# Half of the low parts of the turned probabilities moved from POOL to VectorE in an attention and feed-forward layer

**Profiler page.** One profiled execution on the slowest core, in us unless ns is written; L12 is line 12 of the kernel. 1 busy time (PEld: TensorE's weight loads), 2 busy tenths in 40 slices (PEclk: granted clock), 3 DMA queues, 4 the chain that ended last, 5 costly groups with the idle time before them and its releaser, 6 DMA issues.

```text
span 1086.0 us, 15832 instructions
## 1 busy us (share of the span) xinstructions
PE 1053.4 (97%) x5078; PEld 891.1 (82%) x5078; DVE 760.5 (70%) x2125; ACT 449.0 (41%) x1066; POOL 416.7 (38%) x304
## 2 busy tenths in 40 slices
PE   7799999999999999999999998989999999999997
PEld 6588888888888888888888887868887888788885
DVE  6888777777777777777778888775664355445656
ACT  4555554554555555545544444332322222222220
POOL 6685355363355344345436324450242022213101
PEclk9899999999999999999999999999999999999999
DMA  7866654555644555554453343411021011011022
GB/s 252 248 199 193 218 165 141 181 168 158 177 151 146 166 175 175 170 160 151 130 177 116 122 121 117 148 57 40 1 78 39 0 48 48 19 35 42 10 77 77
DMA packets 72306, 132.95 MB, mean 122 GB/s; under 512 B 7728, under 2 KB 40496, under 8 KB 72240
## 3 DMA queue, kind: packets, MB, share of 16 engines
q1 hardware_dynamic: 65328, 119.57, 35.6%
q10 hardware_dynamic: 6912, 12.59, 3.9%
HBM read 85.98 MB, written 46.14 MB: 122 GB/s over the span
## 4 chain that ended last, share of the span: by engine, by line
PE 87%; DVE 6%; DMA 2%; ACT 2%; issue 2%; POOL 1%; SPq 0%; POOLq 0%; DVEq 0%; ACTq 0%
PE ps L1107 65%; PE ps L1333 10%; PE ps L1142 10%; DVE probs L870 1%; POOL raw L525 1%; ACT probs L651 1%; DMA fraw<-in_w_down 1%; PE ps L1215 1%; DVE turned L881 1%; PE ps L1281 1%; DVE stats L764 0%; PE ps L1185 0%; DVE resid L785 0%; DVE probs L917 0%; DMA resid<-in_x_t 0%
## 5 line engine op out<-in xcount | busy, mean ns | idle before, releaser
L501 POOL TENSOR_TENSOR pt_lo<-pt_lo,pt_hi 128x512 fp32r<-128x512 f32 (+1 forms) x128 | 199.8, 1582 | 356.5 <-ACT pt_hi L604 356.5
L651 ACT ACTIVATE probs<-probs,negmax 128x128 f32<-128x128 f32 (+3 forms) x256 | 140.9, 552 | 233.7 <-DVE negmax L922 233.7
L525 POOL TENSOR_SCALAR raw<-fraw,nthr 128x512 f32<-128x512 f32 x48 | 79.1, 1657 | 208.1 <-DMA fraw<-in_w_gate 133.3
L1107 PE MATMUL ps<-xt_hi,wa_lo 128*128 128x512 f32 x384 | 150.2, 391 | 0.0
L1107 PE MATMUL ps<-xt_lo,wa_hi 128*128 128x512 f32 x384 | 150.1, 391 | 0.0
L1107 PE MATMUL ps<-xt_hi,wa_hi 128*128 128x512 f32 x384 | 149.9, 390 | 0.0
L881 DVE STREAM_TRANSPOSE turned<-probs 128x256 f32<-128x256 f32 (+1 forms) x384 | 136.0, 380 | 2.2
L917 DVE CUSTOM_DVE_ANT_0 probs<-ps,mask 128x256 f32<-128x256 f32 (+2 forms) x192 | 105.0, 552 | 3.7 <-PE ps L1107 1.0
L870 DVE TENSOR_SCALAR probs<-probs,rinv 128x128 f32<-128x128 f32 (+3 forms) x256 | 107.2, 440 | 0.0
L1107 PE MATMUL ps<-wd_hi,mid_hi 128*128 128x512 f32 x256 | 102.1, 399 | 0.8 <-DVE resid L761 0.8
L1107 PE MATMUL ps<-kt,qt_hi 128*128 128x256 f32 (+2 forms) x384 | 102.1, 355 | 0.0
(11 more groups left out here) (134 smaller groups left out, 2326.8 us busy)
## 6 DMA issues: line engine op xcount, KB each, us to landing
aside<-turned SPq DMA_DIRECT2D x64, 640.0 KB, 3.0
pt_lo<-aside SPq DMA_DIRECT2D x256, 160.0 KB, 3.1
resid<-in_x_t SPq DMA_DIRECT2D x16, 256.0 KB, 6.0
raw<-in_w_q SPq DMA_DIRECT2D x16, 256.0 KB, 4.5
fraw<-in_w_up ACTq DMA_DIRECT2D x16, 256.0 KB, 4.4
raw<-in_w_dense SPq DMA_DIRECT2D x16, 256.0 KB, 4.3
resid<-in_x SPq DMA_DIRECT2D x4, 1024.0 KB, 7.8
fraw<-in_w_gate ACTq DMA_DIRECT2D x16, 256.0 KB, 2.7
```

Source lines behind the costliest of these rows:

```text
L501: nc.gpsimd.tensor_tensor(to, to.bitcast(F32), in_quarters(pt_hi[:, :], lo, hi).bitcast(F32), ALU.subtract).then_inc(pt_split, 1)
L525: nc.gpsimd.tensor_scalar(below[m % len(below)], fraw[:, m % FRAW, :], nthr[:, which:which + 1], None, ALU.is_lt).then_inc(below_done, 1)
L651: nc.scalar.activation(t, t, ACT.Exp, bias=negmax[:, n % 2, i:i + 1], scale=SCALE, accum_out=rowsum[:, n % 2, i:i + 1]).then_inc(exp_done, 1)
L1107: last = mm(bank_ap, w, v, start=n == 0, stop=n == len(terms) - 1)
```

**Starting point.**

- median of 3 runs: 1088.3 us (1088.27 to 1090.53)
- profiled execution: 1087.92 us, span 1086.0 us
- TensorE matmul (PE) busy: 1053.4 us, 97%
- VectorE (DVE) busy: 760.5 us, 70%
- ScalarE (ACT) busy: 449.0 us, 41%
- GpSimd (POOL) busy: 416.7 us, 38%
- mean granted clock of TensorE, share of full speed: 0.991

**Task.**

```python
def attention(x, w_q, w_kv, w_dense):            # x: 4 x 512 x 512, 16 heads in 4 groups, 128 wide
    q = einsum('bsh,he->bse', x, w_q)            # 4 groups x 4 heads x 128
    k, v = split(einsum('bsh,he->bse', x, w_kv)) # one k and one v for a group
    scores = where(causal, einsum('bqgpd,bkgd->bgqpk', q, k) * SCALE, -inf)
    probs = softmax(scores)
    ctx = einsum('bgqpk,bkgd->bqgpd', probs, v)
    return einsum('bse,eh->bsh', ctx, w_dense)

def ffn(x, W_up, W_gate, W_down):                # 2048 hidden units, weights ternary: -s, 0, s
    return einsum('bse,de->bsd', silu(x @ t(W_up).T) * (x @ t(W_gate).T), t(W_down))

x = layernorm(x + attention(x, w_q, w_kv, w_dense))
x = layernorm(x + ffn(x, W_up, W_gate, W_down))
```

**Patch.** For every head the low part of key tile 0 (128x512) is made by VectorE. Key tiles 1 to 3 (128x768) stay with POOL. VectorE does it for head n - 1 in slot n, after mid_lo and ahead of v_lo, and after the loop for head 63. TensorE waits for the two parts on a semaphore each.

```diff
-        pt_split = sem("pt_split")
+        pt_split = [sem(f"pt_split{half}") for half in range(len(HALVES))]
...
-            pool.sem_inc(pt_split, START)
+            pool.sem_inc(pt_split[1], START)
...
             def pt_low(head, par):
 
-                for half, (lo, hi) in enumerate(HALVES):
-                    pool.wait_ge(pt_hi_done, START + head * 2 + half + 1)
-                    to = in_quarters(pt_lo[:, par, :], lo, hi)
-                    nc.gpsimd.tensor_tensor(to, to.bitcast(F32), in_quarters(pt_hi[:, :], lo, hi).bitcast(F32),
-                                            ALU.subtract).then_inc(pt_split, 1)
+                lo, hi = HALVES[1]
+                pool.wait_ge(pt_hi_done, START + head * 2 + 2)
+                to = in_quarters(pt_lo[:, par, :], lo, hi)
+                nc.gpsimd.tensor_tensor(to, to.bitcast(F32), in_quarters(pt_hi[:, :], lo, hi).bitcast(F32),
+                                        ALU.subtract).then_inc(pt_split[1], 1)
...
-            for s in (ctx_split, out_added, down_added, masked, normed, v_split, hid_done, hid_split):
+            for s in (ctx_split, out_added, down_added, masked, normed, v_split, pt_split[0], hid_done, hid_split):
                 dve.sem_inc(s, START)
...
+            def pt_low(head, par):
+
+                lo, hi = HALVES[0]
+                dve.wait_ge(pt_hi_done, START + head * 2 + 1)
+                to = in_quarters(pt_lo[:, par, :], lo, hi)
+                nc.vector.tensor_tensor(to, to.bitcast(F32), in_quarters(pt_hi[:, :], lo, hi).bitcast(F32),
+                                        ALU.subtract).then_inc(pt_split[0], 1)
...
                             ctx_low(head - 2, done_b, done_h)
+                    if head:
+                        pt_low(head - 1, 1 - par)
                     if h == 1:
                         dve.wait_ge(v_hi_done, g * B + b + 1)
                         low(v_lo[:], ps[:, V_BANK, :], v_hi[:]).then_inc(v_split, 1)
...
             ctx_low(G * N - 2, B - 1, HPG - 2)
+            pt_low(G * N - 1, 1)
             hidden(0, 0)
...
                     if j < 2:
-                        pe.wait_ge(pt_split, START + head * 2 + j + 1)
+                        pe.wait_ge(pt_split[j], START + head + 1)
```

**Estimate beforehand.** TensorE was taken to set the pace in most heads, VectorE at the start. Start +1.2, last group -0.7 and head 62's product +0.2 summed to +0.7 us: 1089.0 us predicted, range 1086.0 to 1092.5.

**Outcome.** Run time went up by 0.64%.

| | before | after |
|---|---|---|
| median | 1088.42 us (1088.27 to 1090.53, 4 runs) | 1096.14 us (1093.93 to 1098.02, 4 runs) |
| ratio to before | | 1.0064, 95% interval 1.0051 to 1.0076 |
| profiled execution, span | 1087.92 us, 1086.0 us | 1093.93 us, 1092.0 us |

The account below looks back on a forecast made before the run.

Parts of the forecast that it names:

- the price of the instruction: On VectorE, each head's added subtraction takes about 0.65 to 1.14 us, the range of its 128x512 subtractions.
- In the middle the heads give 0.: Some 55 of 64 heads give 0: TensorE is busy throughout, no matmul is removed and VectorE has room.
- The start, forecast at +1.2 us: First heads, where VectorE leads: added waiting and work, less about 2 us from freed divisions, about +1.2 us.
- Standing still for pt_hi and head 0's piece: At the start, VectorE stands still nearly 2 us ahead of v_lo, then works 0.65: +2.5 us.
- head 1's piece: At the start, the new VectorE subtraction of head 1 adds 0.7 us.
- faster divisions one slot later: At the start, POOL ends 1.5 us a head earlier; two or three freed VectorE divisions give back about 2 us.
- The last group, forecast at -0.7 + 0.2 us: Last heads: POOL's comparison starts 1.5 us earlier against added VectorE work, -0.7; head 62's product waits for VectorE, about +0.2.
- half of the pair: On POOL, the change takes one of two instructions, 3.08 us for the pair, so about 1.5 us each.

**Why the prediction was wrong.**

The forecast was no clear change (1089.0 us, at most 1092.5); the kernel took 1096.1 us, 0.64% (0.51 to 0.76) more than before.

**The main cause.** VectorE's new instruction has both operands in SBUF and runs beside POOL's subtraction of the other key tiles, which also reads SBUF. Where it starts behind POOL's, it stands still until POOL's instruction is done. It took 1.42 us on average and up to 2.37 us, against 0.67 us where POOL didn't run. This fills VectorE's spare time, and where there is little of it, TensorE waits for qt_lo, kt or the piece itself. With the second operand taken from PSUM instead, at the same size and with POOL's piece as it was, the instruction took 0.67 us and the kernel 1089.9 us beside 1089.8 us of the kernel before, a ratio of 1.0003 (0.9994 to 1.0013). That kernel also has the instruction one place earlier in VectorE's order and a comparison in place of the subtraction, which leaves the low part out. In that kernel only 10 of 63 instructions started while POOL's piece ran (47 of 64 in the kernel after); those 10 took 0.65 to 0.67 us beside it, and the others missed it. The earlier place with both operands in SBUF wasn't tried, so how much of the time the place gives back, and how much the operand, isn't shown.

The Trainium skill's "SBUF — State Buffer", section "Who interferes with whom", says that `tensor_tensor` on VectorE has no two-port mode but contends with GpSimd's reads when both inputs are in SBUF, and that whichever issues first keeps the shared pair of ports for its whole instruction while the other is fully blocked. The trace agrees: an instruction that started 0.05 us after POOL's of 1.84 us took 2.35 us, and it ended 0.56 us after POOL's. One that started 0.05 us ahead of POOL's took 0.67 us, and then POOL's took 2.34 us.

**The step that failed: the price of the instruction.** The prediction took 0.65 to 1.14 us from VectorE's other subtractions of 128x512. Most of them read one operand from PSUM, and those stay at 0.65 to 0.69 us also where they start while POOL runs. The 1.14 us, at 711.71 us, was a subtraction with both operands in SBUF, begun while POOL made its last two pieces, so it was the one that resembled the new work, and it was taken as the top of a range. In the trace before, POOL's pieces beside it, then one of VectorE's with an operand in PSUM and POOL's pieces beside that:

```profile
709.26 3.04 POOL L501 TENSOR_TENSOR pt_lo<-pt_lo,pt_hi 128x512 fp32r<-128x512 f32 x2
...
98.65 0.68 DVE L731 TENSOR_TENSOR mid_lo<-ps,mid_hi 128x512 fp32r<-128x512 f32 x1
...
98.14 3.11 POOL L501 TENSOR_TENSOR pt_lo<-pt_lo,pt_hi 128x512 fp32r<-128x512 f32 x2 [3.50 <-ACT pt_hi L604]
```

In the kernel after, POOL starts its piece as pt_hi is ready, and in 47 of 64 heads VectorE arrives while it runs, so meeting POOL is the rule.

**"In the middle the heads give 0."** In the trace after this looks right: from head 4 to head 53 the delay of the scores goes from 2.15 to 2.31 us. But VectorE's waits for TensorE and for mid_hi between 60 and 560 us fell from 65 to 7 us, and with so little left it comes late into the next heavier stretch. With the instruction on VectorE for heads 12 to 47 alone the time was that of before (0.9998, 0.9989 to 1.0008); for heads 3 to 51, 5 us more (1.0050, 1.0033 to 1.0067), of which 1.08 us is seen as TensorE's wait for head 54 and 0.5 us as drift before it. Another 1.2 us of its trace fell at a lower granted clock just behind the start, when the first of these heads had hardly begun. What the rest of those 5 us is isn't settled.

**The start, forecast at +1.2 us.** Standing still for pt_hi and head 0's piece cost 2.4 us as forecast (+2.5); head 1's piece cost 1.76 us, not 0.7, because POOL was splitting x beside it; about 2 us were given back by faster divisions one slot later, as forecast. The scores of head 4 came 2.15 us later. The longer piece isn't all of it: with the operand from PSUM head 1's piece took 0.65 us, and the scores of head 4 were still 2.24 us late. With heads 0 to 2 alone on VectorE the kernel took 0.33% (0.22 to 0.45) more, 3.6 us.

**The last group, forecast at -0.7 + 0.2 us.** POOL's earlier end did shorten waits downstream: VectorE's for the comparison went from 1.01 to 0.39 us, TensorE's for wv_lo from 3.8 to 0.7 us. But TensorE's wait for qt_lo at head 62 grew from 4.04 to 4.73 us instead of shrinking, new ones of 1.07 and 0.75 us came at heads 54 and 58, and head 62's product waited 3.46 us for VectorE's piece. Here pieces of up to 1.8 us stood where 0.7 us had been put in, and with the short instruction that reads PSUM the wait at head 62 did shrink, to 3.30 us. The instruction taken from POOL was also shorter than half of the pair: 1.31 us on average, not 1.5.

**What the sum would have been.** Where the instruction stayed short, by the operand from PSUM and the earlier place, the kernel took 0.1 us more than before, near the forecast +0.7 us, but this is in part luck. In its trace the start lost about twice its term (2.24 us for 1.2), head 54 waited 0.64 us where nothing had been put in, and the last group gave back more than its term: TensorE's waits for qt_lo at head 62 and for wv_lo were shorter by 0.7 and 1.4 us. The term that failed first is the length of the one instruction, put in at 0.65 to 1.14 us and measured at 1.42 us on average, times 64.

**What to carry to other kernels.**

Before moving an elementwise instruction between VectorE and POOL, look at where its operands lie and at what the other engine does at that moment: with two operands in SBUF beside a POOL instruction that reads SBUF, price it by the rows that show just this, as the rest of POOL's instruction plus nearly its own time (0.56 us of 0.67 here). Ordering the two engines behind each other may move part of the collision to other instructions: with POOL's piece held back the added instruction was short (0.67 us), VectorE's divisions were longer, and the kernel still took 0.48% more than before (0.32 to 0.64). An engine that is off the critical path has a margin, to be read head by head; once it is spent, the loss can appear in the next heavier stretch and not where the work was added, as at head 54 here.

**What the runs showed of the hardware that was not expected.**

The same waits of TensorE cost different amounts from one execution to the next, through the granted clock. After each wait of 4 us and more the clock stood at 0.50, the lower of its two levels (1.2 against 2.4 GHz), for some us (in the kernel after between 57.4 and 59.0 us, behind a wait of 5.41 us). How long differs: from the scores of head 4 to those of head 5 TensorE was busy throughout in every trace, for 10.89 us at a mean clock of 0.84 in the kernel before, 10.93 us in the kernel after, and 12.1 us at 0.75 in three of the others. With heads 3 to 51 on VectorE, the profiled execution had fewer us of TensorE's waits than the one of before (23.8 against 25.1), but 1059.0 against 1053.4 us of matmul time, at a mean granted clock of 0.987 against 0.991. The kernel before spreads over 1088.2 to 1091.7 us in 17 runs, the slowest at 0.986. This is why one profile beside one other was not enough to price a part of the change.
